# A pixel-pair table, a third first pass, patches moved by DMA, and state halves added on the vector engine, in a four-layer image kernel

## The chip, the cores and the metric

One core of a Trainium2 chip. The metric is device microseconds of one execution, lower is better. Engines: TensorE (PE), VectorE (DVE), ScalarE (ACT), GpSimd (POOL) and SyncE (SP).

## The reference

x is 16 x 32 x 32 x 32 (images, channels, height, width). Four layers run after each other, each on a normalised x (each channel of each image to mean 0 and variance 1), and each is added to x:

```
x = x + L0(gn(x))   2x2 patches (128 numbers) through a mixture of 8 experts, top 2 by a router:
                    out += gate[e] * ((xp @ w1v[e]) * sigmoid(xp @ w1g[e])) @ w2[e]
x = x + L1(gn(x))   deformable 3x3 convolution: offsets and a mask from a 3x3 convolution; 9 taps,
                    each sampled at 4 corners of a fractional position; batch norm, relu
x = x + L2(gn(x))   encoder to 256 states h, convolution over 16 steps, gelu, gated linear unit;
                    layernorm over the 256 states of h + g, decoder to 32 channels
x = x + L3(gn(x))   depthwise 7x7 convolution, layernorm over channels, 32 -> 128 gelu -> 32, scaled
```

All in float32.

## The kernel before, in words

Partitions hold 4 images x 32 channels, so the 16 images are 4 steps (NS) of 4 images (GI). The order of all work is written out by `order(step)`, for step -1 (prologue) to 4 (tail). Each part has a place on a scale of 32 slots per step; `spread` divides a list of parts over a stretch of slots by weights, and every engine then runs its share of the sorted list through `run`. In an engine's queue nothing overtakes. PSUM banks are dealt out by `bank_plan` over the same order; `Banks.vacant`, `filled` and `read` are waits on two semaphores for each bank.

*Layer 0 and the head of layer 1* are made in passes (PASSES). Step 0 has two first passes, images 0 and 1, then 2 and 3 (SPLIT = 2); each later step has one of four images. A pass is: MLP units (`l0_unit`, one expert and one half of its hidden size for two images, 512 tokens; gate, value and out matmuls L1453, L1458, L1469, tanh L884, products L1146 and L1155), the way back to pixels (`l0_tail`), the norm (`l1_norm`), the corner table (`l1_table`), the offset convolution (`l1_conv`, L1502), positions (`l1_om`, `l1_index`) and corner weights (`l1_share`). Patches are made from pixels by `l0_spread`: 16 matmuls with the identity (L1414) and two copies on ScalarE (L860); and back by `l0_tail` with 8 or 16 such matmuls (L1482) and additions that read PSUM.

*The corner table* lies in DRAM. A row is one pixel with its four corners, 4 x 32 channels, 512 bytes. It is made in nine tiles of 128 pixels, four shifted transposes (L1492) and one copy each (L902, L907), and written by SyncE.

*Sampling* (`sample`, `turn`, `dcn`) sets the slots: slot t of a step is tile t, 128 pixels of one image. GpSimd gathers its nine taps by nine indirect DMAs (L811) into one of four buffers (GRING); VectorE weights and adds the corners (L1236, L1237, L1242), TensorE turns the result (L1521), and each 8 tiles a `dcn` (L1530) gives half the pixels of two images. Gather t waits for sample t - 4.

*Layer 2* of the step before runs beside it: for each unit (an image and half its pixels) `l2_y` (L1541), gelu, `l2_g` (L1554), the gated product, `l2_z` (encoder, L1562, K = 128 rows of which 32 have weights), the sum rb (L1276) and its square sqb (L958). rb and sqb have two state blocks of 128 (NB2). `l2_close` makes, for four units (two in the last step), mean, mean of squares and the decoder from both blocks: 3 x 2 x 4 matmuls onto 32 rows each (L1576); then `l2_var` and `l2_end`.

*Layer 3* (`order_l3`): 49 taps, of which PE_TAPS[s] = 11, 11, 11, 20 run on TensorE as diagonal matrices (`pe_tap`, L1590) and the rest on VectorE (`tap`, L1319); then sums, centring, and the MLP (`l3_mlp`, L1618, K = 128 of which one image's 32 rows have weights, four matmuls a half).

A float32 matmul is two instructions in the trace, a transpose one.

## Time and profile before

| | us |
|---|---|
| median of 3 runs | 2235.39 (2219.8 to 2239.59) |
| the profiled execution | 2226.26 |
| its span, first to last instruction | 2224.5 |
| mean granted TensorE clock in it | 0.834 of full |

The profile is of one execution. A row of a timeline has start, duration, engine, line, operation, result <- operands, shape, count; in brackets the idle time before it and what ended it. In windows, each engine's figure is its busy time, with the number of instructions. Busy matmuls are pipelined, so their durations overlap.

### The profile page before, as it was taken

How to read it: one execution, taken by the hardware profiler on the slowest of the kernel's cores; microseconds unless marked ns; L12 is line 12 of the kernel's file. 1: busy time of each engine (PE TensorE's matmuls, PEld its weight loads, DVE VectorE, ACT ScalarE, POOL GpSimd, SP SyncE). 2: the span in 40 equal slices, each digit the busy share in tenths (PEclk: the TensorE clock that was granted, in tenths of full speed). 3: DMA queues.
4: the chain of work that ended last, by engine and by line, in shares of the span. 5: the costliest groups of instructions: out<-in, count | busy, mean ns of one | idle time of the engine just before them, and what ended most of it. 6: DMA issues, size and time to landing. Idle time of an engine off the chain costs nothing.

```text
span 2224.5 us, 13427 instructions
## 1 busy us (share of the span) xinstructions
PE 1506.3 (68%) x4199; PEld 630.1 (28%) x4199; DVE 891.9 (40%) x1256; ACT 533.0 (24%) x859; POOL 1213.3 (55%) x1393
## 2 busy tenths in 40 slices
PE   5935536875357987865486978864558864476987
PEld 2412212332223333322232433322223321132333
DVE  2232244432541323657341323667222329533145
ACT  1111111111212232311321233211312321223343
POOL 7166655666655646567464646667664566753000
PEclk8967776997578989988697989887769987788999
DMA  5011121111231111112131111112231112110000
GB/s 199 15 47 42 44 59 37 42 46 48 79 76 39 44 31 41 33 42 62 56 88 35 44 31 43 35 40 68 67 83 32 35 41 58 50 45 25 19 0 10
DMA packets 69350, 107.43 MB, mean 48 GB/s; under 512 B 20768, under 2 KB 46496, under 8 KB 68896
## 3 DMA queue, kind: packets, MB, share of 16 engines
q0 software_dynamic: 36864, 75.57, 12.4%
q1 hardware_dynamic: 31840, 27.85, 4.3%
q10 hardware_dynamic: 576, 3.15, 0.4%
q8 instruction: 35, 0.57, 0.1%
q14 instruction: 35, 0.29, 0.0%
HBM read 83.02 MB, written 15.07 MB: 44 GB/s over the span
## 4 chain that ended last, share of the span: by engine, by line
PE 37%; another core or an unknown queue 18%; DVE 9%; issue 8%; ACT 6%; DMA 0%; DVEq 0%; SPq 0%; ACTq 0%
PE bank L1554 8%; PE bank L1541 8%; PE bank L1590 3%; DVE rb L1319 2%; PE bank L1453 2%; PE bank L1469 2%; PE bank L1576 2%; PE bank L1458 2%; DVE gt L1236 2%; PE bank L1443 2%; PE bank L1562 2%; PE bank L1618 1%; PE bank L1530 1%; PE bank L1502 1%
## 5 line engine op out<-in xcount | busy, mean ns | idle before, releaser
L811 POOL DMA_INDIRECT gt<-corner_table,idx x1152 | 1160.8, 1008 | 800.0 <-DVE sm L1242 378.5
L1554 PE MATMUL bank<-yg,wts 128*128 128x512 f32 x512 | 248.1, 628 | 60.7 <-issue 38.1
L1541 PE MATMUL bank<-u,wk 128*128 128x512 f32 x512 | 250.2, 635 | 27.6 <-ACT yg L937 16.8
L1264 DVE SCALAR_TENSOR_TENSOR tg<-tg,ae 128x512 f32<-128x512 f32 x64 | 44.4, 694 | 427.2 <-ACT ae L949 367.7
L1155 DVE SCALAR_TENSOR_TENSOR he<-he,bank 128x512 f32<-128x512 f32 x128 | 87.8, 687 | 235.1 <-PE bank L1458 123.0
L1236 DVE TENSOR_TENSOR gt<-gt,cw 128x1152 f32<-128x1152 f32 x128 | 173.1, 1353 | 11.7 <-DMA gt<-corner_table,idx 11.0
L1590 PE MATMUL bank<-xp,musq 128*128 128x512 f32 x212 | 115.1, 689 | 91.0 <-ACT musq L982 74.6
L1319 DVE SCALAR_TENSOR_TENSOR rb<-xp,par,rb 128x1024 f32<-128x1024 f32 x135 | 167.6, 1289 | 0.3
L1458 PE MATMUL bank<-xg,w_sb 128*128 128x512 f32 x256 | 140.6, 632 | 36.1 <-DVE xg L1146 30.3
L1469 PE MATMUL bank<-he,w_sb 128*128 128x512 f32 x256 | 143.9, 645 | 29.0 <-DVE he L1155 21.7
L884 ACT ACTIVATE he<-bank 128x512 f32<-128x512 f32 x128 | 76.4, 597 | 339.8 <-PE bank L1453 207.4
L1554 PEld LDWEIGHTS bank<-yg,wts 128*128 128x128 f32 x512 | 98.7, 200 | 183.0 <-issue 164.2
L1453 PE MATMUL bank<-xp,w_sb 128*128 128x512 f32 x256 | 143.6, 645 | 5.9 <-ACT he L884 5.9
L1541 PEld LDWEIGHTS bank<-u,wk 128*128 128x128 f32 x512 | 101.9, 204 | 151.5 <-issue 123.3
L1521 PE MATMUL bank<-cst,sm 128*128 128x128 f32 x384 | 73.0, 304 | 97.6 <-DVE sm L1242 62.4
L922 ACT ACTIVATE st<-bank 128x384 f32<-128x384 f32 x128 | 62.2, 486 | 278.6 <-remote 149.2
L1443 PE MATMUL bank<-cw,cst 64*128 64x512 f32 x128 | 78.5, 695 | 61.7 <-DVE cw L1136 32.7
L937 ACT ACTIVATE yg<-bank,cb 128x512 f32<-128x512 f32 x64 | 43.9, 685 | 244.3 <-remote 119.8
L1237 DVE TENSOR_TENSOR gt<-gt 128x576 f32<-128x576 f32 x128 | 97.0, 758 | 5.9 <-DVE gt L1236 1.5
L1521 PEld LDWEIGHTS bank<-cst,sm 128*128 128x128 f32 x384 | 51.7, 155 | 166.3 <-issue 78.8
L1530 PE MATMUL bank<-st,wts 128*32 128x512 f32 x192 | 58.0, 750 | 44.5 <-ACT st L922 27.3
L1590 PEld LDWEIGHTS bank<-xp,musq 128*128 128x128 f32 x212 | 43.9, 216 | 148.3 <-ACT musq L982 80.9
(195 smaller groups left out, 1475.0 us busy)
## 6 DMA issues: line engine op xcount, KB each, us to landing
gt<-corner_table,idx POOLq DMA_INDIRECT x1152
corner_table<-tb SPq DMA_DIRECT2D x36, 256.0 KB, 3.5
u<-sqb SPq DMA_DIRECT2D x48, 128.0 KB
w_sb<-w ACTq DMA_DIRECT2D x2, 1024.0 KB, 8.9
out<-X SPq DMA_DIRECT2D x8, 256.0 KB
u<-xg SPq DMA_DIRECT2D x16, 128.0 KB
X<-x SPq DMA_DIRECT2D x1, 1536.0 KB, 18.4
wts<-weights SPq DMA_DIRECT2D x1, 1350.0 KB, 14.6
```

What stands on the lines that cost most here:

```text
L811: pool.indirect_dma_start(gt[:, t % GRING, k].rearrange("p a c -> p (a c)"), None, table, bass.IndirectOffsetOnAxis(ap=idx[s % 2][:, j, g ...
L1236: ch.then(tt(rows, rows, share.unsqueeze(2).to_broadcast([P, 4 * KK, C]), ALU.mult))
L1237: ch.then(tt(gt[:, i, :, 0:2], gt[:, i, :, 0:2], gt[:, i, :, 2:4], ALU.add))
L1319: op = stt(out=y, in0=win, scalar=weight, in1=y, op0=ALU.mult, op1=ALU.add)
L1443: mm(psum[b][:, :], con("expert")[0:8 * NE, e:e + 1].to_broadcast([8 * NE, P]), shares(a)[:, q * HALF:(q + 1) * HALF], start=True, stop=Tr ...
L1453: mm(psum[b][:, :], w1_sb[:, e, 2 + h], xp[:, 2 * q:2 * q + 2].rearrange("p g n -> p (g n)"), start=True, stop=True).then_inc(full[b], 1)
L1458: mm(psum[b][:, :], w1_sb[:, e, h], xg[:, u // 2 % 2], start=True, stop=True).then_inc(full[b], 1)
L1469: mm(psum[2][:, :], w2_sb[:, e, h], he[:, u % 2], start=first, stop=last)\
L1521: op = pe.transpose(psum[3][:, k * P:(k + 1) * P], sm[:, t % 2, k * P:(k + 1) * P], ident)
L1541: op = mm(psum[b][:, :], wk[:, t, d], u4[:, g, at:at + HALF], start=t == 0, stop=t == JJ - 1 and n > 0)
L1554: op = mm(psum[B2.bank(*name)][:, :], w_glu[:, k, col + d * P:col + (d + 1) * P], yg[:, c % 2, k], start=k == 0, stop=k == NB2 - 1)
L1590: op = mm(psum[B2.bank("tap", s, n)][:, :], diag[:, i % DRING], xp3_v[:, y0:y0 + H // 2, t % K7:t % K7 + W], start=i == 0, stop=i == many - 1)
```

## The change

- A row of the table is one pixel and the one below it (2 x 32 channels); a gather fetches the row and the next one, which are the four corners in the order (0,0), (1,0), (0,1), (1,1). Five parts of up to two tiles stand for nine; a part has four transposes for two tiles.
- Step 0 has three first passes: image 0, image 1, images 2 and 3. Units of a single image have 256 tokens. The order of tiles and of `dcn` in step 0 follows.
- Patches are made from pixels, and pixels from patches, by DMAs of 32 rows by 1 KB (`spread_patches`: 16 a step, in step 0 half on ScalarE's queue; `collect_patches`: 4 an image). The norm writes in patch order.
- The large loads, and the zeroing of the table, stand behind the first spread on SyncE; ScalarE's weight loads wait for parameters and the first images.
- `l2_fold` on VectorE adds the two state blocks of rb and of their squares; `l2_close` then needs one block for the mean and one for the squares.
- `l2_z` and the hidden matmuls of `l3_mlp` use the 32 rows that have weights. The encoder's second block stands in rows 32 to 63.
- PE_TAPS is 3, 3, 11, 20.
- Places of the parts are changed.

```diff
-PASSES = ((0, (0, 1)), (0, (2, 3)), (1, ALL), (2, ALL), (3, ALL))
-SPLIT = 2
+PASSES = ((0, (0,)), (0, (1,)), (0, (2, 3)), (1, ALL), (2, ALL), (3, ALL))
+SPLIT = 3
-PE_TAPS = (11, 11, 11, 20)
+PE_TAPS = (3, 3, 11, 20)
...
 def head_a(a):
     if a < SPLIT:
-        parts += [("l1_table", a, t) for t in range(3)] + [("l1_conv", a, (0,))]
-        parts += [("l1_table", a, t) for t in range(3, 6)] + [("l1_conv", a, (1,)), ("l1_om", a, (0,))]
-        parts += [("l1_index", a, (0,)), ("l1_om", a, (1,)), ("l1_index", a, (1,))]
-        parts += [("l1_table", a, t) for t in range(6, TQ)]
-        return parts + [("l1_share", a, (0,)), ("l1_share", a, (1,))]
+        parts += [("l1_conv", a, (0,)), ("l1_table", a, 0), ("l1_table", a, 1), ("l1_om", a, (0,)), ("l1_index", a, (0,))]
+        parts += [("l1_table", a, t) for t in range(2, TPARTS)]
+        parts += [("l1_share", a, (0,)), ("l1_conv", a, (1,)), ("l1_om", a, (1,)), ("l1_index", a, (1,))]
+        return parts + [("l1_share", a, (1,))]
...
 def order_l2(s, lo, hi):
             parts.append(("l2_g", s, c, d))
+        if i:
+            parts.append(("l2_fold", s, cs[i - 1]))
         parts += due
         parts += [("l2_z", s, c, d) for d in range(NB2)]
-    return parts, due
+    return parts, [("l2_fold", s, cs[-1])] + due
...
     if step == 0:
-        put(units_a(1), (0, 6.5))
-        put([("l0_tail", 1)] + head_a(1), (6.5, 11))
-        put([("decoder",)], (11.1, 11.2))
-        put(heads(1), (11.2, 13))
-        put(units_a(2), (13, 22.6))
+        put(units_a(1), (0, 2.5))
+        put([("l0_collect", 1)], (2.5, 2.6))
+        put([("l0_tail", 1)] + head_a(1), (3.2, 5.5))
+        put(units_a(2), (5.6, 11.0))
+        put([("l0_collect", 2)], (11.0, 11.1))
+        put([("l0_tail", 2)] + head_a(2), (11.9, 15.0))
+        put([("decoder",)], (15.1, 15.2))
+        put(heads(1), (15.3, 16.3))
+        put(units_a(3), (16.3, 22.5))
     if step in (1, 2):
-        put(units_a(a), (0, 2, 6), (2, 17, 9), (17, 22.5, len(units_a(a)) - 15))
+        put(units_a(a), (0, 3, 4), (3, 16, 7), (16, 22.5, len(units_a(a)) - 11))
     if step < last:
-        put([("l0_tail", a)], (22.7, 22.8))
-        put(head_a(a), (23.2, 23.4, 1), (25.2, 27.8, len(head_a(a)) - 1))
+        put([("l0_collect", a)], (22.6, 22.7))
+        put([("l0_tail", a)] + head_a(a), (23.9, 24.2, 2), (24.8, 29, len(head_a(a)) - 1))
     if step in (1, 2):
-        put(sum(order_l2(step - 1, 0, 1), []), (3, 17))
-        layer3(step - 1, 17, 31)
+        put(sum(order_l2(step - 1, 0, 1), []), (3, 16))
+        layer3(step - 1, 16, 31)
     if step == last:
-        put(sum(order_l2(last - 1, 0, 1), []), (2, 14))
+        put(sum(order_l2(last - 1, 0, 1), []), (1.2, 14))
...
-    table = nc.dram_tensor("corner_table", (2 * GI * TROWS, 4 * C), F32, kind="Internal").ap()
+    table = nc.dram_tensor("corner_table", (2 * GI * TROWS, 2 * C), F32, kind="Internal").ap()
...
+        def spread_patches(eng, s, images):
+            for dy in range(PT):
+                eng.wait_ge(S["xn0_ready"], s * PT + dy + 1)
+                for dx in range(PT):
+                    for g in images:
+                        at = (dy * PT + dx) * C
+                        eng.dma_start(xp[at:at + C, g], patches[g * C:(g + 1) * C, dy, dx]).then_inc(S["xp_in"], 16)
...
         def _(act):
+            act.wait_ge(S["par_in"], 32)
+            act.wait_ge(S["x0_in"], 16)
...
+            def l2_fold(s, c):
+                dve.wait_ge(S["sq_ready"], (s * 8 + c + 1) * NB2)
+                both, square = rb[:, slot(s, c)], sqb[:, slot(s, c)]
+                ch.then(tt(square[:, 0], square[:, 0], square[:, 1], ALU.add))
+                tt(square[:, 1], both[:, 0], both[:, 1], ALU.add).then_inc(S["folded"], 1)
...
             def l2_z(s, c, d):
-                mm(psum[b][:, :], wenc[:, d * P:(d + 1) * P], u4[:, g, LM + n * HALF:LM + (n + 1) * HALF],
-                   start=True, stop=True).then_inc(full[b], 1)
+                r, at = slice(d * C, (d + 1) * C), LM + d + n * HALF
+                mm(psum[b][:, :], wenc[r, d * P:(d + 1) * P], u4[r, g, at:at + HALF], start=True, stop=True)\
+                    .then_inc(full[b], 1)
             def l2_close(s, q):
-                pe.wait_ge(S["sq_ready"], (s * 8 + cs[-1] + 1) * NB2)
-                for kind, weight, src in (("mu", None, rb), ("sq", None, sqb), ("dec", wdp, rb)):
+                pe.wait_ge(S["folded"], s * 8 + cs[-1] + 1)
+                for kind, half in (("mu", 1), ("sq", 0)):
+                    for c in cs:
+                        g = unit(s, c)[1]
+                        op = mm(psum[b][g * C:(g + 1) * C, :], con("mean256")[:, 0:C], sqb[:, slot(s, c), half],
+                                start=True, stop=True)
...
             def l3_mlp(s, n):
-                    mm(psum[b][:, :], w1_3[:, g], yc[:, n * HALF:(n + 1) * HALF], start=True, stop=True)\
+                    r = slice(g * C, (g + 1) * C)
+                    mm(psum[b][:, :], w1_3[r, g], yc[r, n * HALF:(n + 1) * HALF], start=True, stop=True)\
                         .then_inc(full[b], 1)
```

## Rows read from the trace of the kernel before

**Rows 1.** The profile's page: busy time of each engine in us (share of the span, instructions).
```profile
PE 1506.3 (68%) x4199; PEld 630.1 (28%) x4199; DVE 891.9 (40%) x1256; ACT 533.0 (24%) x859; POOL 1213.3 (55%) x1393
```

**Rows 2.** Windows by stage; columns as in the first line.
```profile
core 0: us, PE busy (x) PEld busy (x) DVE busy (x) ACT busy (x) POOL busy (x), PEclk, DMA share, GB/s
0.00:122.00 122.00, 86.03 (x268) 38.80 (x268) 39.41 (x94) 25.24 (x47) 52.49 (x241) 0.92 0.29 101
122.00:577.00 455.00, 260.48 (x765) 112.62 (x765) 168.54 (x280) 68.96 (x122) 282.94 (x288) 0.77 0.18 49
577.00:1070.00 493.00, 342.13 (x946) 143.38 (x939) 208.37 (x283) 113.36 (x183) 292.04 (x289) 0.83 0.18 48
1070.00:1567.00 497.00, 360.81 (x1021) 150.65 (x1020) 221.66 (x297) 126.61 (x202) 295.23 (x288) 0.85 0.18 48
1567.00:2028.00 461.00, 290.17 (x777) 118.59 (x775) 173.61 (x209) 117.47 (x184) 290.59 (x288) 0.82 0.18 50
```

**Rows 3.** Timeline of GpSimd at the first gather: start, us, instruction, [idle before <- releaser].
```profile
122.38 1.18 POOL L811 DMA_INDIRECT gt<-corner_table,idx  x1 [55.42 <-DMA corner_table<-rb]
123.87 0.95 POOL L811 DMA_INDIRECT gt<-corner_table,idx  x1 [0.30 <-issue]
```

**Rows 4.** The page's chain that ended last, by engine.
```profile
PE 37%; another core or an unknown queue 18%; DVE 9%; issue 8%; ACT 6%; DMA 0%; DVEq 0%; SPq 0%; ACTq 0%
```

**Rows 5.** Timeline around 611 us, a late release.
```profile
605.68 5.33 PE L1530 MATMUL bank<-st,wts 128*32 128x512 f32 x12 [3.92 <-issue]
...
628.85 0.74 ACT L928 ACTIVATE bank<-bank,bi,sc 64x512 f32<-64x512 f32 x1 [23.32 <-remote]
```

**Rows 6.** Timeline of TensorE in the prologue.
```profile
18.09 3.25 PE L1414 MATMUL bank<-xg,cst 128*32 128x256 f32 x32 [18.09 <-DVE xg L1094]
22.09 1.92 PE L1424 MATMUL bank<-par,xp 128*128 128x8 f32 x16 [0.76 <-issue]
...
32.84 2.07 PE L1453 MATMUL bank<-xp,w_sb 128*128 128x512 f32 x2
...
104.21 7.89 PE L1502 MATMUL bank<-xpad,wts 128*108 128x512 f32 x18
```

**Rows 7.** Timeline of ScalarE, end of the prologue's units.
```profile
85.76 0.60 ACT L869 ACTIVATE fl<-bank 128x512 f32<-128x512 f32 x1 [2.17 <-PE bank L1469]
```

**Rows 8.** Timeline of VectorE in the prologue.
```profile
89.20 1.28 DVE L1083 BATCH_NORM_STATS2 bst<-X 64x6 f32<-64x512 f32 x2
...
91.27 0.81 DVE L1177 TENSOR_SCALAR xpad<-X,mv,rs 64x1024 f32<-64x1024 f32 x1
112.51 0.61 DVE L1185 TENSOR_TENSOR cw<-bank,bb 128x432 f32<-128x432 f32 x1 [20.44 <-PE bank L1513]
...
116.56 0.61 DVE L1185 TENSOR_TENSOR cw<-bank,bb 128x432 f32<-128x432 f32 x1
```

**Rows 9.** Timeline of SyncE's queue: DMA issues.
```profile
1140.07 10.03 SPq L660 DMA_DIRECT2D u<-sqb  x16
```

**Rows 10.** DMA issues: count, KB each, median us from issue to landing.
```profile
corner_table<-tb SPq DMA_DIRECT2D x36, 256.0 KB, 3.5
```

**Rows 11.** Timeline of TensorE, the z matmuls of one unit.
```profile
808.05 1.88 PE L1562 MATMUL bank<-u,wenc 128*128 128x512 f32 x4
```

**Rows 12.** Chain in order of time: start, us, what.
```profile
802.45 5.29 PE bank L1576 x48
```

**Rows 13.** Groups by line: busy us, mean ns of one.
```profile
L1576 PE MATMUL bank<-sqb,cst 128*32 128x512 f32 x128 | 19.3, 605 | 0.0
...
L1344 DVE TENSOR_TENSOR sqb<-sqb 128x512 f32<-128x512 f32 x8 | 5.2, 688 | 13.2 <-ACT sqb L998 13.2
```

**Rows 14.** The page's costliest groups: busy us, mean ns of one.
```profile
L1155 DVE SCALAR_TENSOR_TENSOR he<-he,bank 128x512 f32<-128x512 f32 x128 | 87.8, 687 | 235.1 <-PE bank L1458 123.0
L1236 DVE TENSOR_TENSOR gt<-gt,cw 128x1152 f32<-128x1152 f32 x128 | 173.1, 1353 | 11.7 <-DMA gt<-corner_table,idx 11.0
...
L1319 DVE SCALAR_TENSOR_TENSOR rb<-xp,par,rb 128x1024 f32<-128x1024 f32 x135 | 167.6, 1289 | 0.3
```

More of the change, by code:

```diff
@@ L44, with sums, tiles, last_tile @@
 ALL = tuple(range(GI))
[L45 to L46 removed]
+PASSES = ((0, (0,)), (0, (1,)), (0, (2, 3)), (1, ALL), (2, ALL), (3, ALL))
+SPLIT = 3
 def last_pass(s):
[L50 to L65 removed]
+    return s + SPLIT - 1
+def sums(s):
+    bunches = ((0,), (1,), (2, 3)) if s == 0 else ((0, 1), (2, 3))
+    return [(images, n) for images in bunches for n in range(2)]
+def summed(s, m):
+    return sum(len(sums(i)) for i in range(s)) + m
+def tiles(s):
+    return [(g, n * NJ + j, m) for m, (images, n) in enumerate(sums(s)) for j in range(NJ) for g in images]
+TILES = [tiles(s) for s in range(NS)]
+def last_tile(s, m):
+    return max(t for t, tile in enumerate(TILES[s]) if tile[2] == m)
+def place_in(s, m, g):
+    images = sums(s)[m][0]
+    return images.index(g) if len(images) > 1 else m % 2
 def used(a, u):
@@ L116, with tiles_of, tiles_in @@
 ])
+def tiles_of(t):
+    return range(2 * t, min(2 * t + 2, TQ))
+def tiles_in(slot, t=TPARTS):
+    return sum(len(tiles_of(i)) for i in range(slot, t, TRING))
 class Banks:
@@ L243, in bank_plan @@
         for kind, *k in order(step):
-            if kind == "l0_spread":
-                use(small, *((("xp", k[0], i)) for i in range(2)))
-            elif kind == "l0_route":
+            if kind == "l0_route":
                 use((2,), ("router", k[0]))
@@ L257, in bank_plan @@
                     use((2,), ("out", a, (u - 1) // PAIR))
-            elif kind == "l0_tail":
-                use(small, *(("back", k[0], i) for i in range(2)))
             elif kind == "s4d":
@@ L607, in span, with summed_up, tokens, collect_patches @@
             return halves[0], slice(halves[0] * NJ, (halves[-1] + 1) * NJ), slice(images[0] * KK, (images[-1] + 1) * KK)
+        def summed_up(eng, s, n):
+            if PE_TAPS[s]:
+                B2.read(eng, "tap", s, n)
+            else:
+                eng.wait_ge(S["y3_ready"], sum(not k for k in PE_TAPS[:s]) * 2 + n + 1)
+        def tokens(buf, images):
+            return buf[:, images[0] * TOK:(images[-1] + 1) * TOK]
+        def spread_patches(eng, s, images):
[5 more added lines that the diff above has]
+                        eng.dma_start(xp[at:at + C, g], patches[g * C:(g + 1) * C, dy, dx]).then_inc(S["xp_in"], 16)
+        def collect_patches(eng, a, images):
+            for i in range(len(bunches(a))):
+                B0.read(eng, "out", a, i)
+            for g in images:
+                i = [i for i, bunch in enumerate(bunches(a)) if g in bunch][0]
+                k = (g - bunches(a)[i][0]) * TOK
+                for dy in range(PT):
+                    for dx in range(PT):
+                        at = (dy * PT + dx) * C
+                        eng.dma_start(patches[g * C:(g + 1) * C, dy, dx], oT[i][at:at + C, k:k + TOK])\
+                           .then_inc(S["o_in"], 16)
         def run(eng, parts, end=None):
@@ L1253, in l2_head @@
                 r = rows(GROUPS[s][i])
-                images, n = GROUPS[s][i], max(g // 2 * 2 + 1 for g in GROUPS[s][i])
+                images = GROUPS[s][i]
+                n = max(m for m, (some, half) in enumerate(sums(s)) if some[-1] <= images[-1])
                 B1.read(dve, "dcn", s, n)
@@ L1323, in l3_sum @@
                 ch.wait()
+                if not PE_TAPS[s]:
+                    for n in range(2):
+                        h = slice(n * HALF, (n + 1) * HALF)
+                        tt(ya[:, 0, h], ya[:, 0, h], ya[:, 1, h], ALU.add).then_inc(S["y3_ready"], 1)
+                    return
                 ch.then(tt(ya[:, 0], ya[:, 0], ya[:, 1], ALU.add))
```

286 lines of the change are left out of this document (140 added, 146 removed).

## The prediction

> **What bounds the kernel now.** I read the page's summary first [rows 1]: no engine is full. The profiled execution took 2226.26 us around a span of 2224.5; TensorE is busy 1506, VectorE 892, GpSimd 1213. Then one window for each part of the program [rows 2]. The reader is to see six parts: a prologue of 122 us before the first gather, four steps of 455, 493, 497 and 461 us, and a tail of 197 us. Each step issues 288 gathers. Gathers of one tile follow each other at 1.25 us (0.95 busy, 0.30 between) [rows 3], so nine take 11.3 and 32 tiles 361 us. The steps take 94 to 136 us more. Inside a step TensorE is busy 57% to 73%, VectorE 37% to 45%: nothing is a bound by itself. The chain of waits [rows 4] says how they share it: TensorE 37%, VectorE 9%, ScalarE 6%, and 18% "another core or an unknown queue". On one core that entry is a wait that ended without a known cause. Its pattern is in [rows 5]: twelve matmuls end at 611.01, and the ScalarE instruction that waits only for them starts at 628.85. I can't explain these late releases and count them as a risk of both signs.
>
> So a step is a coupled ring: the engines run a written order, a gather may run only four tiles ahead of VectorE's samples, and time goes where an order waits.
>
> **The change, part by part.**
>
> *Prologue.* Before: patches at 18.09, router 22.09, 16 MLP units of 512 tokens from 32.84 to 85.76, normalised image at 92.1, first gather 122.38 [rows 3, 6, 7, 8]. The three loads that now stand alone let the statistics begin earlier, but ScalarE issues its four weight loads ahead of its first activation; no row prices that, I take 3 us gained (0 to 6). The spread becomes 16 DMAs on two queues: sixteen issues took 10.03 us on SP, so 5 for eight, and a DMA of this order lands after 3.5 [rows 9, 10], against 4.0 us for matmuls and copies: 4 lost. The units: 52.9 us for 16 at 512 columns, TensorE full. At 256 columns 26.5; the share's matmul, its product and the next value matmul leave about 0.2 us a pair uncovered, so 28: 25 gained. Collecting by DMA costs 0.4 + 4 x 0.63 + 3.5 = 6.4 us against 2 for matmuls: 4 lost. From the normalised image on, before: 30.3 us. Now conv half 0 (18 instructions, 7.9), 8 transposes (1.2), copy and turn (1.2), VectorE's position work (4.0 from 112.51 to 116.56 [rows 8]), beside it 10 transposes and five DMA issues with 3.5 to land: 17 us. 13 gained. Sum: 3 - 4 + 25 - 4 + 13 = 33 us. Bounds: 20 if the DMAs cost double, 42 if they hide.
>
> *Step 0.* It gets a third first pass. The half that left the prologue's units comes back: 25 us of TensorE. One more conv: 36 instructions at 7.89/18 = 0.44, 16 us [rows 6]. One more pass on VectorE: 2.9 of norm (89.20 to 92.1), 8 of positions, about 3 of corner shares (fewer elements than the positions), 14 us. Removed: 64 patch matmuls at 3.25/32 = 0.10 and some transposes, 8 us. TensorE gains 33 us in a step where it is busy 260 of 455, VectorE 14. Slots 16.3 to 22.5 of the order now hold 32 units: 32 x 3.3 = 106 us of TensorE where gathers need 70; they had 9.6 slots. I take a quarter of the 47 us added: 12 lost. Bounds: 20 gained, if the denser early slots remove waits, and all 47 lost.
>
> *Steps 1 and 2, TensorE.* Eight taps go to VectorE: 8 x 2 halves x 2 instructions at 0.43 to 0.44: 14 us. The z matmul of block d uses rows 32d to 32d+31 only: 1.88 us for four instructions [rows 11]; if the two blocks run side by side, 0.86 is saved, 8 units: 7 us. The last layer's hidden matmuls use one image's 32 rows each: eight instructions, 3.4 us; side by side 2.6 less, twice: 5 us. Overlap of neighbours is seen here only for column groups: 48 instructions of the close took 5.29 us, 0.11 each, against 0.43 for full ones [rows 12]. So the last two are worth between 0 and 12 together. The fold removes 16 of those 48, but at 0.11: 1.8 us a close, 3.5 a step. Whoever multiplies by the group's mean of 605 ns [rows 13] gets five times too much. Tables: 18 transposes fewer, 2 us. Patches: 64 instructions fewer, 5 us, and six ScalarE copies with the tables'. Sum 36 us out of 342 to 361.
>
> *Steps 1 and 2, VectorE.* Eight taps at 1289 ns [rows 14] are 10.3 us, 16 fold additions at 688 ns (equal shape, both inputs in SBUF) [rows 13] 11.0: 21 us on 208 to 222. Each fold stands before the next z and waits for two squares that ended a unit ago; behind it queue z additions and samples. The close now waits for a fold instead of a square, 1.4 us more.
>
> What reaches the end? TensorE is 37% of the chain and about 70% busy, so half of the 36: 18 us gained a step. VectorE is 9% of the chain and 45% busy: a quarter of 21, 5 lost. Net 13 a step, 26 for two. Bounds: all TensorE and no VectorE, 72 gained; no TensorE and all VectorE, 42 lost.
>
> One rule of the Trainium skill speaks against the row groups. "TensorEngine Tiling (Array Packing)", Key Properties: "Changing tiling mode (not just tile) drains the TensorE". The column-tiled close next to full matmuls shows no gap that I can read in these rows. If a drain of 0.2 us (my estimate from a matmul's 0.63 us in the groups against its pace of 0.43) came twice with each of 40 groups, it would add 16 us, and the sum would be 2189.
>
> *Step 3 and tail.* z saves 7; the fold 8 instructions for each of four closes, where only two images overlap, so 0.22 each: 7; VectorE gets 11. No tap moves (20 on TensorE in the last). Half and a quarter: 4 gained; in the tail the last close pays 1.4 us for its folds and the hidden matmuls, behind ScalarE's activations, give 0.5 each. I take 6 for both (0 to 15).
>
> *Tables.* The gather still fetches four corners of 32 channels, so its 1152 requests keep their size; cost nothing. If each came as two requests of half the size, GpSimd would need up to 361 us more a step; I hold that for excluded, since one index still names one stretch of memory.
>
> Sum: 2226 - 33 + 12 - 26 - 6 = 2173 on the profiled execution. It lies 9 us under the median of the three runs (2235.39) and inside their 20 us; later runs may lie on either side, so I give 2172, 3% under 2235.
>
> **The rivals.**
> - *Full credit.* Denser early slots leave the late releases less room, and all 36 us a step count: 2226 - 33 - 72 - 12 = 2109. For: the 18% of the chain. Against: other waits end those stretches.
> - *The gather waits for its pass.* Tiles 8 and 16 of step 0 need the indices and tables of passes 1 and 2, which stand in the order up to slots 5.5 and 15, the second one slot ahead. A pass takes 122.38 - 89.20 = 33 us from norm to first gather. Two uncovered passes are 66 us, and the sum 2239: no difference. Against: with gathers as the bound each slot is 11 us of cover.
> - *VectorE's order becomes the bound: slower.* Place: slots 16 to 29 of steps 1 and 2, where each has a sample (2.6: 1353 ns and two adds of half and a quarter its size), 3.8 taps (4.9) and up to 3.4 units at 0.69 + 0.34 (3.5), together 11.0 of the gathers' 11.3 us [rows 14]. From the point where waits push a slot over 11.3, each VectorE microsecond delays a sample, that the ring, and TensorE's relief buys nothing: 2226 - 33 + 26 (step 0) + 42 + 11 (step 3's folds) = 2272. Against: a slot had 10.4 before (3.45 taps, 3.3 units), and TensorE, with 3.3 us a unit and one tap instruction pair a slot, was the later one.
> - *Row groups don't overlap.* 27 + 20 us of TensorE stay, 12 a step and half of it on the path, 18 in all: 2190. Still faster.
>
> **How the numbers follow.** Forecast with its own spread of 2130 to 2205, the row groups' failure inside it: 0.52. Full credit 0.16. Waiting passes 0.18, VectorE-bound 0.14. A measurement of this kernel tells about 1% from no change. Faster by over 1% (under 2213): 0.52 + 0.16 + 0.04, the waiting case with one pass covered, = 0.72. Same: 0.14. Slower: 0.14. The range goes from 2095 to 2248: it leaves out most of the slower case and the far end of full credit.
>
> **What would show it.** First gather near 89 us (right: 80 to 100). Step 0 longer than 455 by 0 to 30, gathers idle before tiles 8 and 16 under 10 us each. Four z instructions near 1.0 us instead of 1.88. A close of 32 instructions in 3.5 us. Steps 1 and 2 of 470 to 490. VectorE near 960 us busy. I am wrong if the steps grow while TensorE falls, or if "unknown queue" moves by more than 60 us.

## The result and the profile after

The changed kernel takes 2261.27 us (median of 17 runs, 2238.73 to 2268.57) against 2237.03 of the kernel before beside it (17 runs): ratio 1.0114, interval 1.0079 to 1.0148, **slower by 1.1%**. The forecast was 2172. In a later set of runs the same kernel stood at 1.0001 (0.9946 to 1.0055), and the kernel before at 2196 to 2244 from set to set; what moves them by one per cent is open (the sets ran on several chips, but two sets on one and the same chip stood at 2244 and 2200), so a variant is compared with the kernel before of its own set (experiments 1 to 4, 5 to 8, 9 to 12, 13 to 16, 17 and 18). The forecast is wrong by either ratio.

The profiled execution took 2248.15 us. The page's busy times and its chain, against [rows 1] and [rows 4]:

```profile
PE 1461.8 (65%) x3836; PEld 609.1 (27%) x3836; DVE 970.8 (43%) x1408; ACT 520.4 (23%) x861; POOL 1223.1 (54%) x1393
...
PE 41%; another core or an unknown queue 19%; issue 16%; DVE 16%; ACT 7%; SPq 1%; DMA 0%; ACTq 0%; DVEq 0%
```

TensorE's busy time is down 45 us, at a lower granted clock (0.807 against 0.834). Busy time multiplied by the clock, an estimate of the work at full speed, is down 76, near what the forecast's terms add up to. VectorE is up 79, where the terms gave 67. The span is 22 longer. One window for each stage (us, then busy time and instructions of each engine, granted TensorE clock, DMA share, GB/s), against [rows 2]:

```profile
0.00:87.00 87.00, 51.20 (x188) 33.74 (x189) 29.39 (x86) 17.67 (x44) 53.20 (x241) 0.94 0.39 122
87.00:592.00 505.00, 301.08 (x810) 136.43 (x808) 190.96 (x346) 77.25 (x154) 281.95 (x288) 0.78 0.17 45
592.00:1076.00 484.00, 332.84 (x834) 133.78 (x835) 242.82 (x329) 109.75 (x175) 301.95 (x288) 0.82 0.19 49
1076.00:1591.00 515.00, 344.14 (x860) 137.04 (x860) 223.93 (x299) 118.66 (x185) 292.64 (x288) 0.80 0.17 46
1591.00:2042.00 451.00, 272.69 (x740) 107.98 (x738) 194.80 (x241) 117.19 (x185) 293.36 (x288) 0.78 0.19 51
2042.00:2246.00 204.00, 159.89 (x408) 60.10 (x408) 88.94 (x110) 79.85 (x120) 0.00 (x0) 0.87 0.03 8
```

The prologue gives 35 us, as forecast. Step 0 takes 50 back. Steps 1 and 2 are 9 shorter and 19 longer, step 3 is 10 shorter, the tail 8 longer (each against the kernel before, 460.7 and 196.7 in the last two). A second profile of the same kernel (experiment 5) has steps of 511, 481, 468 and 446 us and a tail of 212.5: step 0 is long in both, while step 2 differs by 47 between the two. In step 0 GpSimd's timeline has two long stretches of idle time, before tile 16 and before tile 21, and a shorter one before tile 8:

```profile
206.40 2.10 POOL L897 DMA_INDIRECT gt<-corner_table,idx  x1 [9.62 <-DMA corner_table<-rb]
...
337.99 1.22 POOL L897 DMA_INDIRECT gt<-corner_table,idx  x1 [27.55 <-DMA corner_table<-rb]
...
424.38 0.94 POOL L897 DMA_INDIRECT gt<-corner_table,idx  x1 [28.98 <-DVE sm L1333]
```

Tiles 8 and 16 wait for their corner table: that is the rival "the gather waits for its pass", cheap at the first place and dear at the second. The third pass as the timeline of all engines has it, from its patches' way back to its indices:

```profile
297.59 5.50 SPq L677 DMA_DIRECT2D xg<-fl  x8
...
300.04 4.04 PE L1608 MATMUL bank<-st,wts 128*32 128x512 f32 x6 [1.95 <-issue]
...
303.87 1.36 DVE L1261 TENSOR_TENSOR X<-X,xg 64x512 f32<-64x512 f32 x2 [10.47 <-DMA xg<-fl]
...
312.96 0.73 ACT L1018 ACTIVATE bank<-bank,bi,sc 32x512 f32<-32x512 f32 x1 [13.06 <-remote]
...
319.26 0.82 DVE L1268 TENSOR_SCALAR xpad<-X,mv,rs 64x1024 f32<-64x1024 f32 x1
...
320.13 9.47 PE L1579 MATMUL bank<-xpad,wts 128*108 128x512 f32 x18 [16.04 <-DVE xpad L1268]
...
331.21 0.61 DVE L1276 TENSOR_TENSOR cw<-bank,bb 128x432 f32<-128x432 f32 x1 [8.46 <-PE bank L1590]
```

The steps follow each other, a DMA's latency, a late result (the 13.06: the matmuls that ScalarE waited for had ended at 304.1, 9 us earlier), the norm, and TensorE idles 16.04 us for the normalised image; GpSimd idles from 310.4 on, because it had run out of tiles that have indices. So a part of this wait too is a late release. The stretch before tile 21 is the next image set's router, its patches by DMA, the units close behind:

```profile
379.19 3.58 PE L1512 MATMUL bank<-par,xp 128*128 128x8 f32 x16 [12.30 <-issue]
...
402.59 0.22 DVE L1193 TENSOR_REDUCE m<-bank 128x8 f32<-128x64 f32 x1 [20.49 <-remote]
```

The router's matmuls end at 382.8 and VectorE sees them at 402.6, 20 us late; the samples for which gathers wait stand behind it in VectorE's queue. That is the pattern of [rows 5], which I had counted as "a risk of both signs". It is shown in small just after the first gathers. Three of TensorE's instruction pairs are:

```profile
109.62 0.59 PE L1543 MATMUL bank<-xp,w_sb 128*128 128x256 f32 x2
...
110.33 0.70 PE L1547 MATMUL bank<-xg,w_sb 128*128 128x256 f32 x2
...
112.25 0.70 PE L1532 MATMUL bank<-cw,cst 64*128 64x256 f32 x2
```

and the instructions whose last wait is for them start at

```profile
118.25 0.38 ACT L967 ACTIVATE he<-bank 128x256 f32<-128x256 f32 x1 [9.90 <-remote]
...
123.16 0.42 DVE L1249 SCALAR_TENSOR_TENSOR he<-he,bank 128x256 f32<-128x256 f32 x1 [12.89 <-remote]
...
145.55 0.42 DVE L1240 TENSOR_TENSOR xg<-xp,bank 128x256 f32<-128x256 f32 x1 [5.18 <-remote]
```

8, 12 and 33 us after the end of their matmul. Gathers run without a break from 87.1 to 143.4. I call the time between such an end and the start of what waits, where it is over a microsecond, a late stretch. Their union over a trace (from the waits of every ScalarE and VectorE instruction) is 674 us before and 614 after; the expectations below go by a count that came out some 40 to 70 us lower (612 and 570). None lies in the prologue, and in the tail, where no gathers run, none reaches beyond the first 5 us. Only TensorE's results are late: before, 127 of 531 waits for it are over a microsecond late, and of 509 waits for ScalarE and VectorE two, by 1.6 us at most.

What answers to [rows 6] to [rows 8] is the prologue: router matmuls from 20.73, units from 32.32 to 61.7 (29.4 us for 16 of 256 tokens), norm at 66.96, first gather at 87.13. What answers to [rows 11] is the z of one unit, in the timeline of TensorE, alone and with a sample's turn between its two blocks:

```profile
718.30 1.12 PE L1642 MATMUL bank<-u,wenc 32*128 32x512 f32 x2
719.35 0.55 PE L1598 MATMUL bank<-cst,sm 128*128 128x128 f32 x3
719.83 1.12 PE L1642 MATMUL bank<-u,wenc 32*128 32x512 f32 x2
720.88 3.70 PE L1620 MATMUL bank<-u,wk 128*128 128x512 f32 x8
...
2118.97 1.13 PE L1642 MATMUL bank<-u,wenc 32*128 32x512 f32 x4
2120.02 3.70 PE L1620 MATMUL bank<-u,wk 128*128 128x512 f32 x8
```

Four side by side take 1.05 us to the next instruction, where four full ones take 1.72 (of 1.88 in [rows 11]): the row groups overlap. But a pair alone takes 1.05 as well, where two full ones take 0.86. In step 1, four of eight units have other work in between, and lose 0.4 each where the others gain 0.7. And the fold, [rows 13] at its 0.69 us, is waited for. Who waited for it (the view by line: us, times), first before, where it is the last square, then after, where it is the last fold:

```profile
PE bank L1576: 26.7, 5
...
PE bank L1653: 54.1, 9
```

The closes wait 27.4 us more in all. There are ten of them, so that is 2.7 us more for each, not 1.4.

### The profile page after: what moved, and what is told of

It is laid out like the page before. It is cut to its first block, busy times and chain, and to the rows that moved or that the text cites. A ratio compares the mean times of both kernels' runs of the same rounds, so it can differ in the third digit from the quotient of the medians.

```text
span 2246.2 us, 13023 instructions
## 1 busy us (share of the span) xinstructions
PE 1461.8 (65%) x3836; PEld 609.1 (27%) x3836; DVE 970.8 (43%) x1408; ACT 520.4 (23%) x861; POOL 1223.1 (54%) x1393
## 4 chain that ended last, share of the span: by engine, by line
PE 41%; another core or an unknown queue 19%; issue 16%; DVE 16%; ACT 7%; SPq 1%; DMA 0%; ACTq 0%; DVEq 0%
PE bank L1633 8%; PE bank L1620 6%; PE bank L1559 4%; PE bank L1547 4%; PE bank L1543 3%; DVE rb L1418 3%; PE bank L1532 3%; DVE gt L1327 2%; PE bank L1579 2%; PE bank L1675 2%; PE bank L1608 2%; DVE gt L1328 1%; PE bank L1653 1%; PE bank L1642 1%
## 5 line engine op out<-in xcount | busy, mean ns | idle before, releaser
L897 POOL DMA_INDIRECT gt<-corner_table,idx x1152 | 1169.9, 1016 | 807.8 <-DVE sm L1333 406.5
L1620 PE MATMUL bank<-u,wk 128*128 128x512 f32 x512 | 239.5, 611 | 21.0 <-issue 9.9
L1249 DVE SCALAR_TENSOR_TENSOR he<-he,bank 128x512 f32<-128x512 f32 (+1 forms) x144 | 90.1, 626 | 293.8 <-ACT he L967 109.3
L1418 DVE SCALAR_TENSOR_TENSOR rb<-xp,par,rb 128x1024 f32<-128x1024 f32 x151 | 187.5, 1290 | 0.0
L1547 PE MATMUL bank<-xg,w_sb 128*128 128x512 f32 (+1 forms) x288 | 144.2, 584 | 39.4 <-DVE xg L1240 33.1
L1559 PE MATMUL bank<-he,w_sb 128*128 128x512 f32 (+1 forms) x288 | 152.4, 613 | 21.3 <-issue 13.6
L1532 PE MATMUL bank<-cw,cst 64*128 64x512 f32 (+1 forms) x144 | 84.9, 673 | 114.4 <-ACT he L967 69.8
L967 ACT ACTIVATE he<-bank 128x512 f32<-128x512 f32 (+1 forms) x144 | 79.0, 549 | 336.3 <-PE bank L1543 178.6
L1543 PE MATMUL bank<-xp,w_sb 128*128 128x512 f32 (+1 forms) x288 | 149.0, 601 | 4.8 <-ACT he L967 4.2
L1579 PE MATMUL bank<-xpad,wts 128*108 128x512 f32 x216 | 103.1, 636 | 35.2 <-DVE xpad L1268 26.6
L1675 PE MATMUL bank<-xp,musq 128*128 128x512 f32 x148 | 82.3, 712 | 65.0 <-issue 39.6
L1598 PEld LDWEIGHTS bank<-cst,sm 128*128 128x128 f32 x384 | 53.0, 160 | 196.7 <-issue 104.0
```

What stands on the lines that cost most here:

```text
L897: pool.indirect_dma_start(gt[:, t % GRING, k].rearrange("p a c -> p (a c)"), None, corners, bass.IndirectOffsetOnAxis(ap=idx[s % 2][:, j, ...
L1418: op = stt(out=y, in0=win, scalar=weight, in1=y, op0=ALU.mult, op1=ALU.add)
L1532: mm(psum[b][:, 0:w], con("expert")[0:8 * NE, e:e + 1].to_broadcast([8 * NE, P]), tokens(shares(a), images), start=True, stop=True).then_i ...
L1543: mm(psum[b][:, 0:w], w1_sb[:, e, 2 + h], tokens(xpf, images), start=True, stop=True).then_inc(full[b], 1)
L1547: mm(psum[b][:, 0:w], w1_sb[:, e, h], xg[:, u // 2 % 2, 0:w], start=True, stop=True).then_inc(full[b], 1)
L1559: mm(psum[2][:, 0:w], w2_sb[:, e, h], he[:, u % 2, 0:w], start=first, stop=last)\
```

## The experiments

Theory: the loss is in the order of step 0 (A). Rival: VectorE's new work in the later steps (B).

**1. Two first passes.** PASSES, SPLIT, the bunches of `sums(0)` and the places of step 0 as before:

```
-PASSES = ((0, (0,)), (0, (1,)), (0, (2, 3)), ...
+PASSES = ((0, (0, 1)), (0, (2, 3)), ...
-SPLIT = 3
+SPLIT = 2
```

> The changed kernel with two first passes instead of three: images 0 and 1 together, then 2 and 3, placed in step 0 as in the kernel before; the pixel-pair table, the folds, the taps and the row groups stay. Theory A (the third pass and its tight slots cost more in step 0 than the prologue gets back): the prologue grows from 87 to about 115 us, step 0 falls from 505 to about 460, and the total is 2240 or less, 20 us under the changed kernel. Theory B (the loss sits in the VectorE work of the later steps): the prologue's gain and step 0's loss cancel within 5 us, step 0 stays over 480, and the total is over 2255.

2171.88 us, 0.9955 (0.9912 to 0.9999) of the kernel before. Prologue 114.5, step 0 462.1: 27 us more and some 45 less. By the stages it is A. The total can't confirm the forecast 20 us: the changed kernel isn't in this set, and its ratio is 1.0114 in one set and 1.0001 in another. The pixel-pair table, the folds, the row groups and the taps are all still in.

**2. No folds.** `l2_fold` left out of the order, the close from both blocks.

> The changed kernel with the close of layer 2 as before: no additions of state halves on VectorE, 48 matmul instructions instead of 32. Theory A: 11 us of VectorE a step that mostly lie beside other work; the total moves by less than 10 us, steps 1 and 2 by less than 5 each. Theory B (the VectorE order is the bound in steps 1 to 3): each fold stands before a sample, steps 1, 2 and 3 give back 8 us each, and the total falls by 20 us or more to 2240.

2187.45, 0.9986 (0.9941 to 1.0031). Steps 1 to 3 take 475, 479 and 441, which the two profiles of the changed kernel (484, 515 and 450; 481, 468 and 446) don't tell from no change, so B isn't shown. The tail takes 191.6, and its loss (204.6 and, in the second profile, 212.5) is the folds': among the changed kernel and its variants that gather all nine taps without a rest, the five without folds have tails of 191 to 195, the six profiles with folds and the complete output 200 to 213. In the tail's TensorE groups (busy, mean ns, idle before), first of the changed kernel,

```profile
L1653 PE MATMUL bank<-sqb,cst 128*32 128x512 f32 x32 | 12.0, 891 | 18.9 <-DVE sqb L1376 18.9
```

then without folds:

```profile
L1654 PE MATMUL bank<-rb,cst 128*32 128x512 f32 x32 | 9.1, 697 | 5.0 <-ACT sqb L1046 5.0
L1654 PE MATMUL bank<-sqb,cst 128*32 128x512 f32 x32 | 7.8, 611 | 0.0
```

18.9 us of waiting against 5.0, to save 32 column-tiled instructions of 7.8 us together. The clock falls as well: over the tail's four closes the granted clock is 1.00, 0.62, 0.68 and 0.58, and without folds 1.00, 1.00, 1.00 and 0.76.

**3. Eleven taps.** `PE_TAPS = (11, 11, 11, 20)`.

> The changed kernel with 11 depthwise taps on TensorE in every step, as before, instead of 3 for the layers of the first two image sets. Theory A (TensorE sets the later half of steps 1 and 2): steps 1 and 2 grow by 5 to 14 us each, the total is 2270 or more. Theory B (VectorE sets it): they fall by 5 to 10 us each and the total is 2245 or less. Neither: no change within 7 us, so the late releases and not the two engines' loads set the steps.

2205.9, 1.0078 (1.0037 to 1.0118). Steps 1 and 2 take 467 and 481. Against 484 and 515, or 481 and 468 in the second profile, that is inside what two profiles of one kernel differ by. None of the three cases is borne out in the steps: eight taps more or less on VectorE can't be told by this.

**4. Full-height matmuls.** K = 128 for z and for the hidden layer.

> The changed kernel with full-height matmuls again for the encoder's z and for the last layer's hidden layer (128 rows of weights, zeros in the rows of the other blocks). If neighbours in different row groups run side by side, four z instructions take 1.88 us here and near 1.0 us in the changed kernel, TensorE is busy some 30 us more, and each of the last three steps grows by up to 6 us, the total by 6 to 25. If they do not run side by side, the four take the same time in both kernels, and the total moves by less than 7 us either way.

2228.84, 1.0189 (1.0117 to 1.0261), the slowest of these four, in the direction of the first expectation, though the changed kernel is not in this set; steps 487, 482 and 451. TensorE is busy 1480.7 instead of 1461.8. The time of four instructions is 1.88 again.

**5. The changed kernel again**, as a mark for the next three.

> The changed kernel itself, as a mark on this chip for the variants that run beside it. Its ratio to the kernel before is 1.0114 on the first chip; if the chips differ only by a factor, it is 1.008 to 1.015 again, and step 0 takes 500 to 515 us with idle stretches of 25 to 30 us before tiles 16 and 21.

2201.36, 1.0001 (0.9946 to 1.0055). Step 0 takes 511 us with 29.6 before tile 16 and 27.5 before tile 21: the stages' pattern repeats, the total's ratio does not.

**6. Looser order in step 0**, nothing else:

```
-        put(units_a(2), (5.6, 11.0))
-        put([("l0_collect", 2)], (11.0, 11.1))
-        put([("l0_tail", 2)] + head_a(2), (11.9, 15.0))
+        put(units_a(2), (5.6, 9.4))
+        put([("l0_collect", 2)], (9.4, 9.5))
+        put([("l0_tail", 2)] + head_a(2), (10.2, 12.6))
         put([("decoder",)], (15.1, 15.2))
-        put(heads(1), (15.3, 16.3))
-        put(units_a(3), (16.3, 22.5))
+        put(heads(1), (13.0, 13.1, 1), (13.1, 13.2, 1), (14.6, 14.7, 1))
+        put(units_a(3), (15.3, 22.5))
```

> The changed kernel with another order in step 0, nothing else: the third pass's units in slots 5.6 to 9.4 instead of 5.6 to 11, its head in 10.2 to 12.6 instead of 11.9 to 15, and the next image set's patches ahead of its router by one and a half slots. Theory A (a gather runs four tiles ahead of its sample, so tile 16 wants the third pass by slot 12, and the order gave it in slot 13 to 15): the 27 us before tile 16 fall under 12, the 29 before tile 21 under 18, step 0 takes 475 to 490 and the total falls by 15 us or more. Theory B (step 0 is long because TensorE has 33 us more to do there, wherever that stands): the idle time moves to tiles 10 to 14, step 0 stays over 498 and the total within 8 us of the changed kernel.

2178.53, 0.992 (0.9873 to 0.9966), 23 us under the run beside it. GpSimd's timeline, its idle stretches in the later half of step 0:

```profile
335.35 0.95 POOL L897 DMA_INDIRECT gt<-corner_table,idx  x1 [14.60 <-DVE sm L1333]
380.71 0.95 POOL L897 DMA_INDIRECT gt<-corner_table,idx  x1 [9.62 <-DVE sm L1333]
405.26 0.94 POOL L897 DMA_INDIRECT gt<-corner_table,idx  x1 [13.61 <-DVE sm L1333]
```

The stretches are those before tiles 16, 19 and 20 (14.6 us, where A had under 12), and tile 16 no longer waits for a table but for a sample. Step 0 takes 488 instead of 511, and that 23 is also the difference of the medians, while the other stages of the two profiles differ by 8 to 13 us each, either way. A is shown for these 23 us: the same work, in another order. The other 33 by which step 0 is longer than the 455 before are not.

**7. Two passes, no folds.** Both edits.

> The changed kernel with two first passes and without the folds: what is left is the table of pixel pairs, the patches by DMA, the row groups and the eight taps moved to VectorE. If the third pass and the folds cost independently (as two first passes gave 1.6% and no folds 1.3% against 1.0114, measured on another chip), the ratio to the kernel before is near 0.983; if both freed the same wait, it stays at 0.99 or above. The tail takes 190 us instead of 201, since a close there waits for its fold.

2169.83, 0.9889 (0.9826 to 0.9953); step 0 460, tail 191.2. That lies between the two cases, and its interval reaches to both.

**8. The same with eleven taps.**

> As the run with two first passes and no folds, but with 11 taps on TensorE in all steps: VectorE then has no more work than before. If VectorE's order is what lengthens steps 1 and 2, they fall by 5 us each against that run; if TensorE's is, they grow by 5 each; if neither, the totals agree within 7 us.

2165.55, 0.9851 (0.9777 to 0.9924). The ratios of runs 7 and 8 differ by 0.4%, well inside their intervals: the third case, as far as this spread can tell, although the profiled steps 1 and 2 are 6 and 13 us longer than in run 7, as "TensorE's is" would have it. The load that moves between the two engines makes no difference in the total that these runs can tell.

What does? The next kernels leave gathers out. **9 and 10: no gathers**, in the kernel before and in the changed one:

```
-                    pool.indirect_dma_start(
-                        gt[:, t % GRING, k].rearrange("p a c -> p (a c)"), None, corners,
-                        ...
-                    ).then_inc(gathered[t % GRING], 16)
+                    pool.memset(gt[:, t % GRING, k], 0.0).then_inc(gathered[t % GRING], 16)
```

> The kernel before without its gathers: GpSimd writes zeros into the sample buffers by nine short memsets a tile, so the deformable samples are left out of the output and every other instruction stands. Theory A (the late releases of TensorE's results come with the gathers): no ScalarE or VectorE instruction starts more than 1.5 us after the matmul it waited for, where 612 us of the span lie in such stretches in the kernel before; the four steps take 360 to 390 us, TensorE's own time with small waits, and the total is 1750 to 1900. Theory B (they belong to TensorE itself, whatever GpSimd does): the stretches stay over 300 us and the total over 1950.

> The changed kernel without its gathers, in the same way; the samples are left out of the output. With no gather to wait for, TensorE is what bounds a step, and its relief must show in full: steps 1 and 2 are 25 to 40 us shorter each than in the kernel before without gathers, the prologue 33 shorter, step 0 up to 33 longer, the total 70 us or more below. If steps 1 and 2 differ by under 10 us, TensorE's relief was paid back on VectorE and not lost to the gathers.

1745.91 us from the kernel before, 1798.02 from the changed one. No late stretch is left in either, and "unknown queue" is gone from both chains. The chain of the kernel before:

```profile
PE 74%; DVE 17%; ACT 5%; issue 2%; DMA 1%; SPq 0%; DVEq 0%; ACTq 0%
```

So theory A of run 9 holds in its cause; the total is 4 us under its 1750, and the first three steps take 324, 396 and 395 instead of 360 to 390. Against run 10's expectation, the change is *slower* by 52 us here. The windows by stage (from the first sample of each step), steps 0 to 2, of the kernel before without gathers:

```profile
131.00:455.00 324.00, 252.63 (x806) 111.11 (x806) 176.13 (x297) 73.47 (x130) 42.90 (x288) 0.86 0.04 11
455.00:851.00 396.00, 341.33 (x1013) 144.10 (x1013) 217.96 (x296) 128.14 (x204) 43.00 (x288) 0.94 0.05 13
851.00:1246.00 395.00, 339.12 (x964) 141.88 (x964) 211.41 (x271) 125.93 (x200) 43.06 (x288) 0.93 0.05 13
```

and of the changed one:

```profile
98.00:506.00 408.00, 299.42 (x833) 136.22 (x833) 201.90 (x367) 81.26 (x160) 43.12 (x288) 0.84 0.04 10
506.00:895.00 389.00, 323.63 (x867) 129.28 (x867) 237.29 (x321) 121.90 (x191) 42.59 (x288) 0.89 0.05 13
895.00:1281.00 386.00, 321.12 (x850) 127.00 (x850) 230.33 (x295) 120.23 (x188) 42.81 (x288) 0.90 0.05 12
```

Step 0 grows by 84 us: TensorE's busy time by 47 and the time in which it waits by 37. Steps 1 and 2 shrink by 7 and 9. TensorE's busy time falls by 18 in each, half of the 36 that I had counted, while its granted clock goes from 0.94 and 0.93 to 0.89 and 0.90; busy time multiplied by the clock, as an estimate, falls by 33 and 26. So most of the counted work is gone, and the lower clock takes half of it back. VectorE's busy time grows by 19, and its share of the chain from 17% to 24%. That is the branch of the expectation in which the relief is paid back and not lost to the gathers; how much of it VectorE took and how much the clock, no run here separates. Neither number needs a gather to be small.

**11. Memsets of the gathers' length.** Eight long ones and nine short ones a tile.

> The changed kernel with memsets in place of the gathers, eight long ones and nine short ones a tile, so that GpSimd is as busy as before (about 10 us a tile) and no byte is gathered; the samples are left out of the output. If the late releases come from the gathers' own transfers and descriptors, they vanish here as without gathers and the total is 1850 to 2000, set by GpSimd's 32 tiles of 10 us or by TensorE. If GpSimd's being busy is enough, they stay, at 300 us or more, and the total is over 2100.

1820.43 against 1798.02 with short memsets alone, and no late stretch. A busy GpSimd is not the cause.

**12. Gathers of half the bytes.** The other two corners are left out of the output.

> The changed kernel with gathers of half the bytes: each of the 1152 fetches two corners of a place instead of four, so the other two corners' part is left out of the samples. If the bytes of the gathers in flight hold back TensorE's results, the late stretches fall from 570 us to about half, and the total by 60 us or more. If the count of gathers matters and not their bytes, both stay within 5% and 20 us.

2247.39 against 2244.39 of the kernel before, 1.0033 (0.9959 to 1.0108), 630 us of late stretches (614 in the changed kernel). Half the bytes change nothing.

**13. Looser order, no folds** (6 and 2 together).

> The changed kernel with the looser order of step 0 and without the folds: both prices taken back, three first passes kept. If they add (23 us for the order; 9 to 13 us in the tail and some 5 in step 3 for the folds), the ratio to the kernel before is 0.975 to 0.985 and the tail takes 190 us. If they free the same waits, it is 0.99, as with the order alone.

2164.08, **0.9852 (0.9801 to 0.9902)**. By the stages both prices are taken back: step 0 490, tail 191.3. The total stands at the edge of the first case, and its interval reaches to the second. Of the kernels with three first passes it is the fastest against the kernel before, and 1.5% under it; within the intervals it ties with run 8.

**14. The same with eleven taps.**

> As the run with the looser order and no folds, with 11 taps on TensorE in all steps again, so that VectorE has 10 us less and TensorE 14 us more in each of steps 1 and 2. By the runs without gathers, TensorE is the chain's larger share there: 3 to 8 us a step slower, 6 to 16 in all. If the late releases hide it, no difference within 7 us.

2169.95, 0.9865 (0.9826 to 0.9904): 6 us more than run 13, at the lower end of the first case and within the 7 of the second. It can't be told from no difference.

**15. The kernel before with the row groups alone.**

> The kernel before with the row groups alone: z and the hidden matmuls of the last layer on 32 rows of weights. TensorE is busy 25 to 33 us less (z 14, hidden layer 18, from the two kernels' totals by line). If a microsecond of TensorE in steps 1 to 3 counts by half, the total is 12 to 16 us (0.6%) under the kernel before, the tail 3 of them; if the gathers' late releases take it, the ratio is 0.998 to 1.002.

2227.03, 1.0122 (1.0078 to 1.0166): *slower*, and neither case had that. All its z stand four together and take 1.06 us. Its late stretches sum to 670 us. TensorE is busy 1500.1 us, 6 less than in the kernel before and not 25 to 33, at a granted clock of 0.823 against 0.834. With fewer microseconds of TensorE in an unchanged order the time rose by 1.2%; why is open. Run 4, which takes the row groups out of the changed kernel, was slow too, so no sign of their worth in the total is shown.

**16. Three gathers a tile**, memsets for the other taps.

> The changed kernel with three gathers a tile instead of nine, memsets for the other six taps, which are left out of the samples. Gathers of half the bytes left the late stretches at 563 us, so the count should matter: if the delay comes from each gather, 384 instead of 1152 leave about a third, 150 to 250 us, and the total is near 1900. If any gather in flight holds the releases back, they stay over 400 us.

1801.63, and no late stretch at all: neither expectation, since a third of the gathers leaves not a third of the delay but none. The time is that of no gathers (1798).

**17. Six gathers a tile.**

> The changed kernel with six gathers a tile; the other three taps are zeros in the samples. With three a tile the late stretches were gone, with nine they are 510 to 570 us. If the delay is proportional to how long GpSimd gathers without a break, six (7.5 us a tile against the 12 us that the other engines need) leave gaps in most tiles: late stretches under 100 us, total under 1850. If the count decides, two thirds of nine: 300 us or more, total over 2000.

1830.77; late stretches 44 us, 31 of them in step 0. GpSimd's timeline in step 1:

```profile
600.70 0.49 POOL L897 MEMSET gt<- 128x128 f32 x3 [3.84 <-DVE sm L1336]
601.46 0.95 POOL L900 DMA_INDIRECT gt<-corner_table,idx  x1 [0.27 <-POOL gt L897]
602.72 0.94 POOL L900 DMA_INDIRECT gt<-corner_table,idx  x1 [0.30 <-issue]
```

**18. All nine gathers, with a rest after every third.** Complete output.

```
                     ).then_inc(gathered[t % GRING], 16)
+                    if k % 3 == 2:
+                        for _ in range(8):
+                            ch.did(pool.memset(rest[:, :], 0.0))
+                            ch.wait()
```

> The changed kernel with all its gathers and a rest of GpSimd, eight short memsets in a row, about 1 us, after every third gather. The gathers then take near 15 us a tile, 470 a step. If TensorE's results are held back only while gathers follow each other without a break, the late stretches fall under 150 us and the total is 2150 to 2230 although the gathers are a third slower. If a break of 1 us does not help, the stretches stay over 450 us and the total rises to 2400 or more.

2417.24 us, 1.1007 (1.0941 to 1.1072), and not one late stretch. The rest was longer than planned:

```profile
699.95 0.94 POOL L898 DMA_INDIRECT gt<-corner_table,idx  x1 [0.30 <-issue]
700.89 1.42 POOL L904 MEMSET rest<- 128x32 f32 x8
702.58 0.95 POOL L898 DMA_INDIRECT gt<-corner_table,idx  x1 [0.27 <-POOL rest L904]
```

Three gathers with their rest take 5.2 to 6.0 us, a tile 16.7 on average, and GpSimd alone is 68% of the chain. The total says "no help". The trace says what the late releases hang on: the same 1152 gathers, not in an unbroken run, have none. The rest also lowers the mean rate, from 0.80 gathers a microsecond in an unbroken run to 0.54; whether the break or the rate counts, no run here separates. In the kernel before, of 54 unbroken runs of gathers 25 are one tile long; apart from one result that is 11 us late, where such a run followed another by 0.7 us, all delays of 10 us and more, up to 35, belong to runs of 27 gathers or more. What in the chip a gather takes from TensorE's signals is not shown. A shorter rest, about 1 us after each ninth gather, is the version to try next; it wasn't tried.

## Why the prediction was wrong

*What bounds the kernel.* The row that said it was on the page, "another core or an unknown queue 18%", and [rows 5] showed one case of 18 us. I counted it on both sides at once and so at nothing. Without gathers the two kernels lose 479 and 451 us of their span (2224.5 to 1745.8, 2246.2 to 1795.3), and memsets that keep GpSimd as busy (run 11) bring back only 22 of it. That "time goes where an order waits" was right; which wait was missing. The sign of being wrong that the prediction named, steps that grow while TensorE falls, came true; the other, "unknown queue" moved by more than 60 us, did not (from 18 to 19% of the span, about 25 us).

*Where the miss lies.* The sum was 2173 and the profiled execution 2248: 75 us. Of these 38 are in step 0, 36 in steps 1 and 2, 4 in step 3 and the tail, and -2 in the prologue. In the second profile, of 2208 and from another set, step 0 is 44 over its term, steps 1 and 2 are 15 under theirs, step 3 and the tail 7 over, and the prologue 1 under. So step 0 is the part that fails each time; why step 2 was 47 us longer in the first profile is open.

*Prologue, -33:* measured -35. The units' 28 us were 29.4; from the norm to the first gather 20.2 us, 13 less than before, as in the sum. The router began 1.4 us earlier, where 3 gained and 4 lost make it 1 later; the first unit began 0.5 earlier, and collecting by DMA cost 2 instead of 4.

*Step 0, +12:* measured +50, +56 in the second profile and, without gathers, +84. **This is the step that failed.** "With gathers as the bound each slot is 11 us of cover" is false for a gather: it runs four tiles ahead of its sample, so tile 16's gather comes due in slot 12, and the order gave its pass in 11.9 to 15. The "quarter of the 47 us" had no row behind it. The work itself was sized right: TensorE's busy time rose by 41, and by 47 without gathers, and multiplied by the granted clock, an estimate, by 34 in both pairs, where 33 was forecast. My rival for tiles 8 and 16 had the mechanism; its price of 33 us each was 10 and 28 in the trace, and it left out tile 21, where the router stands between two image sets with DMA latencies that matmuls didn't have. Run 6 gives 23 us back by order alone. The 33 that are left come with the third pass, since run 1 without it is back at 462; how they divide between its work and its waits is open.

*Steps 1 and 2, -13 each:* measured -9 and +19 in one profile, -12 and -29 in the other; -7 and -9 without gathers. With gathers this term is neither confirmed nor refuted. The 36 us of TensorE were 18 of busy time in runs 9 and 10, at a lower granted clock, and half the z pairs stand alone. The Trainium skill, "TensorEngine Tiling (Array Packing)", Key Properties, had the rule: "Changing tiling mode (not just tile) drains the TensorE". My estimate of a drain was 0.2 us, and the trace agrees with that size, 1.05 where 0.86 is full pace, alone or four together; that the 0.19 is a drain no row shows. As a term of the total it stays small. What I had not asked is what stands between the two halves of a pair. VectorE's 21 us were 19; their credit can't be told apart from nothing (runs 3, 8, 14).

*The fold in step 3 and the tail, "1.4 us" more a close:* 2.7 more over all ten closes, and in the tail, with four of them, 18.9 against 3.7, so 3.8 more a close. The mechanism was named and the term sized at a half to a third of it: the close waits for both squares, then both additions, behind what VectorE has queued. -6 for both stages was -2 (-10 and +8, 204.6 against 196.7), and +1 in the second profile. Without folds (runs 2, 7, 8, 13 and 14) the tail takes 191 to 195. Its clock is part of that, as run 2 shows.

*Tables, 0:* right; 1016 ns a gather against 1008.

*The rival on the other side,* VectorE's order as the bound in slots 16 to 29, gave 2272, near the measured value, by the wrong mechanism: with 11 taps or without folds these steps change by no more than two profiles of one kernel do, and the loss that repeats is in step 0.

## What to carry to other kernels

Work that leaves a prologue is not hidden because the next stage has idle time: for each thing it makes, find who wants it first, and count how far ahead that one runs. When the chain of waits has a share without a cause, make one kernel without the suspected traffic before pricing anything else; here the traffic was worth 450 us, where the change under study moved the time by 24. An addition that saves four cheap matmuls and stands alone in front of them costs its wait, not its duration.

## What the runs showed of the hardware

- While GpSimd issues indirect DMAs one after the other (0.95 us and 0.30 between), TensorE's results reach the waiting engines up to 35 us late, the last ones up to 8 us after the run of gathers has ended; results of ScalarE and VectorE are not late. Halving the bytes changes nothing (630 us of late stretches against 614), a GpSimd as busy with memsets has none, six gathers a tile with three memsets 44 us, three none, nine with a rest after each third none.
- Without gathers the mean granted clock is 0.919 against 0.834 in the kernel before; in the changed one 0.878 against 0.807. The kernel with less work for TensorE had the lower clock both times, and without gathers half of the work saved a step in steps 1 and 2 did not show as busy time saved.
- Float32 matmuls of 512 columns on 32 rows, from the first start to the next instruction: two instructions alone 1.05 us, four in two row groups 1.05; on 128 rows two take 0.86 and four 1.72.
